# Message passing over sorted edges: order of the first loads, banks for turned edges and one-hots, and the way of the partition ends

**Trace summary.** How to read it: one execution, slowest core, us unless ns; L and a number is a source line. 1 busy time by engine, 2 the same in 40 slices (tenths; PEclk the granted TensorE clock), 3 DMA queues, 4 the chain that set the end, 5 groups by cost and what they waited for, 6 DMA issues and landing times.

```text
span 2103.9 us, 46263 instructions
## 1 busy us (share of the span) xinstructions
PE 1700.2 (81%) x13749; PEld 1604.1 (76%) x13749; DVE 1871.2 (89%) x3941; ACT 1743.2 (83%) x3134; POOL 1548.8 (74%) x1640
## 2 busy tenths in 40 slices
PE   5978878888788788788778878878878878878886
PEld 5867878777777777788777778778767768768776
DVE  3799999999899899899899899899988989989987
ACT  2788989888888888888888888888888888888884
POOL 5677777777777777777777777777777777777772
PEclk9989999999899899889889989989988998988998
DMA  8533433434334333433433433433433333343331
GB/s 235 168 106 99 142 99 103 138 98 138 103 98 131 110 98 111 130 98 106 135 98 99 143 97 98 143 98 98 130 111 98 113 128 98 107 135 98 99 101 27
DMA packets 106898, 240.21 MB, mean 114 GB/s; under 512 B 45851, under 2 KB 72603, under 8 KB 99840
## 3 DMA queue, kind: packets, MB, share of 16 engines
q0 software_dynamic: 52224, 107.06, 19.4%
q1 hardware_dynamic: 53516, 132.54, 18.0%
q10 hardware_dynamic: 1128, 0.25, 0.1%
HBM read 229.98 MB, written 9.74 MB: 114 GB/s over the span
## 4 chain that ended last, share of the span: by engine, by line
DVE 32%; POOL 22%; issue 16%; PE 16%; DMA 12%; DVEq 1%; SPq 0%; ACT 0%; POOLq 0%
POOL landing L754 22%; DMA landing<-xs_table,src_i 11%; DVE tbuf L1278 6%; DVE tbuf L1269 5%; DVE Z L1262 4%; DVE Z L1346 4%; PE ps_sum L897 4%; PE ps_z L880 4%; DVE onehot L1250 4%; PE ps_z L883 4%; DVE ps_dve L1309 2%; DVE logit L1284 1%; PE ps_edgeT L846 1%; DVE item_pen L1305 1%; DMA x_in<-in_x_dram 1%
## 5 line engine op out<-in xcount | busy, mean ns | idle before, releaser
L754 POOL DMA_INDIRECT landing<-xs_table,src_i x1600 | 1517.5, 948 | 497.5 <-issue 460.4
L880 PE MATMUL ps_z<-we_sb,edgeT 128*128 128x128 f32 x3264 | 693.1, 297 | 10.0 <-DVE bad L1208 6.1
L883 PE MATMUL ps_z<-xr_buf,onehotT 128*128 128x128 f32 x3264 | 679.1, 292 | 0.0
L897 PE MATMUL ps_sum<-Z,onehot 128*128 128x132 f32 x3200 | 466.3, 294 | 175.0 <-DVE Z L1346 121.2
L897 PEld LDWEIGHTS ps_sum<-Z,onehot 128*128 128x128 f32 x3200 | 406.8, 198 | 198.5 <-DVE Z L1346 137.0
L880 PEld LDWEIGHTS ps_z<-we_sb,edgeT 128*128 128x128 f32 x3264 | 546.2, 210 | 11.1 <-DVE bad L1208 6.2
L883 PEld LDWEIGHTS ps_z<-xr_buf,onehotT 128*128 128x128 f32 x3264 | 543.3, 209 | 0.0
L1051 ACT ACTIVATE tbuf<-Z 128x512 f32<-128x512 f32 x408 | 259.1, 635 | 221.7 <-DVE Z L1262 221.6
L1262 DVE TENSOR_TENSOR Z<-ps_z,landing 128x512 f32<-128x512 f32 x400 | 272.8, 682 | 110.8 <-DMA landing<-xs_table,src_i 107.0
L846 PE MATMUL ps_edgeT<-ident,landing 128*128 128x128 f32 x1632 | 273.2, 293 | 71.5 <-ACT edgeT L1021 66.2
L1250 DVE TENSOR_TENSOR onehot<-iota_f,ps_dve 128x512 f32<-128x512 f32 x408 | 273.4, 671 | 38.8 <-PE ps_sum L897 38.8
(11 more groups left out here) (131 smaller groups left out, 1111.9 us busy)
## 6 DMA issues: line engine op xcount, KB each, us to landing
landing<-in_edge_attr_dram SPq DMA_DIRECT2D x51, 2048.0 KB
landing<-xs_table,src_i POOLq DMA_INDIRECT x1600
x_in<-in_x_dram SPq DMA_DIRECT2D x51, 64.0 KB
xr_in<-xr_table SPq DMA_DIRECT2D x51, 64.0 KB
out_dram<-y_out SPq DMA_DIRECT2D x51, 64.0 KB
xr_buf<-xr_table SPq DMA_DIRECT2D x50, 64.0 KB
xs_table<-landing SPq DMA_DIRECT2D x2, 896.0 KB
Z<-in_x_dram SPq DMA_DIRECT2D x2, 672.0 KB
```

What stands on the lines that cost most here:

```text
L754: nc.gpsimd.indirect_dma_start(gath[b][:, t, :], None, table, bass.IndirectOffsetOnAxis(ap=src_i[:, b, t:t + 1], axis=0))\
L880: nc.tensor.matmul(ps_z[q][:, j, :], edgeT[:, q, j, :], we_sb[:, :], start=True, stop=False)
L883: mm = nc.tensor.matmul(ps_z[q][:, j, :], onehotT[:, q, j, :], xr_buf[:, b, :], start=False, stop=True)
L897: mm = nc.tensor.matmul(sums_of(w)[:, 0:ZC], OHv[:, b, t, :], Zv[:, b, t, :], start=(t == 0), stop=(t == T - 1))
```

**Old kernel.**

| what | value |
|---|---|
| time, median of 3 | 2104.54 us (2104.53 to 2105.12) |
| the profiled execution | 2105.83 us, span 2103.9 us |
| granted TensorE clock, mean | 0.906 |
| busy: PE / DVE / ACT / POOL | 1700.2 / 1871.2 / 1743.2 / 1548.8 us |
| gathers from the table (POOL, line 754) | x1600, 1517.5 us busy, mean 948 ns, 497.5 us idle before them |
| last gather's data landed, span's end | 2071.0 us, 2103.9 us |
| busy from 1000 to 2000 us: PE / DVE / ACT / POOL | 811.72 / 902.66 / 847.59 / 756.52 us |
| transposes of edges in window 0 (chain) | begin at 55.93, 61.84, 67.75, 73.67, 79.58 us |

**Reference program.**

```python
# N = 6250 nodes, E = 206250 edges, receivers (dst) sorted, D = 128, 4 heads of 32
sent   = x[src] @ Ws + Ws_b
e_att  = sent + edges @ We + We_b
recv   = x[dst] @ Wr + Wr_b
logits = mish(e_att + recv) . attn_w + attn_b          # one number per edge and head
w      = exp(logits - segment_max(logits, dst)[dst])
w      = w / segment_sum(w, dst)[dst]
out    = layernorm(x + segment_sum(w * e_att, dst))
```

**Modification.** The load of x's first 128 rows moves ahead of the loads of all of x. The receivers' row block of window 1 is made directly on TensorE, as that of window 0 was, so that window 1 does not read the table in memory; 8 batches of the receivers' table stay in window 0 and 5 go to window 1. Turned edges get two PSUM banks in place of one. Turned one-hots get one bank for two groups, and one copy by ScalarE for both. The first and last values of each partition are stored to memory and loaded back as rows by DMAs, which the queue of SP issues ahead of the window's load of edges; only the last window still turns them on TensorE. The search for unsorted receivers moves from window 1 to the end.

```diff
-SUM_NEXT = {5: [0], 6: [1], 7: [2, 3]}
+SUM_NEXT = {5: [0, 1], 7: [2, 3]}
 SUM_LAST = {0: [4], 1: [5], 2: [6], 3: [7]}
 SUM_END = {0: [4], 1: [5], 3: [6, 7]}
 WARM = {2: 6, 3: 10}
 NCONST = 3
 FIRST_T, FIRST_XR, BASES = 2, 4, 7
+XR_FIRST = {g: [g] for g in range(8)}
+XR_SECOND = {0: [8, 9], 1: [10, 11], 2: [12]}
...
+        far_dram = nc.dram_tensor("far_rows", [H, P, 2], F32).ap()
+        val_dram = nc.dram_tensor("val_rows", [H, P, 2], F32).ap()
...
-        ps_edgeT = ps("ps_edgeT", [P, GT, P])
-        ps_turned = [ps(f"ps_turned{i}", [P, 512]) for i in range(2)]
+        ps_edgeT = [ps(f"ps_edgeT{i}", [P, GT, P]) for i in range(2)]
+        ps_turned = ps("ps_turned", [P, 512])
...
+            def turn_far(w, b):
+
+                wait_apart(sp, prep, w * PREP + PREP, past_sp)
+                sp.dma_start(far_dram.rearrange("h p k -> p h k"), far_ends[:, b, :, :]).then_inc(far_stored, 16)
+
+            def items(w, b):
+
+                wait_apart(sp, far_stored, w * 16 + 16, past_sp)
+                if not isinstance(w, int) or w > 0:
+                    wait_apart(sp, seg, w * SEG, past_sp)
+                sp.dma_start(item_far[:, :, :], far_dram).then_inc(far_landed, 16)
+                wait_apart(sp, ends_ready, w + 1, past_sp)
+                sp.dma_start(val_dram.rearrange("h p k -> p h k"), ends_val[:, :, :]).then_inc(val_stored, 16)
+                wait_apart(sp, val_stored, w * 16 + 16, past_sp)
+                sp.dma_start(item_val[:, :, :], val_dram).then_inc(val_landed, 16)
+                if there(w + 2):
+                    wait_apart(sp, far_landed, w * 16 + 16, past_sp)
+                    turn_far(w + 1, 1 - b)
...
             def load(w, b, start):
-
+                wait_apart(sp, z_ready, at(w - 2, NG - 1), past_sp)
+                load_receivers(b, first_row(w))
+                wait_apart(sp, prep, (w - 1) * PREP, past_sp)
+                load_receiver_indices(b, start)
+                items(w - 2, b)
                 wait_apart(sp, edgeT_ps, at(w - 2, NG - 1), past_sp)
                 load_edges(b, start)
 
-                wait_apart(sp, z_ready, at(w - 2, NG - 1), past_sp)
-                load_receivers(b, first_row(w))
-
-                wait_apart(sp, prep, (w - 1) * PREP, past_sp)
-                load_receiver_indices(b, start)
...
+            sp.dma_start(x_in[:, 0, :], x[0:P, :]).then_inc(x_landed[0], 16)
...
-            sp.dma_start(x_in[:, 0, :], x[0:P, :]).then_inc(x_landed[0], 16)
             load_edges(0, 0)
...
                 store_columns(xs_dram, xs_stage, a, z, s_table)
+                if a == 0:
+                    sp.wait_ge(s_base, 2)
+                    load_own_x(1, first_row(1))
             sp.wait_ge(s_table, 16 * 2 * len(TABLE_STORES))
             load_edges(1, S - M)
+            next_senders(0, 1, 2 * S - M)
             for a, z in XR_STORES:
+                if a == 0:
+                    sp.wait_ge(edgeT_ps, at(0, NG - 1))
+                    load_edges(0, 2 * S - M)
+                    turn_far(0, 0)
+                    items(0, 0)
                 done = sum(a <= lo for lo, _ in BATCHES)
                 sp.wait_ge(s_xs, NB + done)
                 store_columns(xr_dram, xr_stage, a, z, s_xrtable)
             sp.wait_ge(s_xrtable, 16 * 2 * len(XR_STORES))
-            sp.wait_ge(s_base, 2)
-            load_receivers(1, first_row(1))
+            load_own_receivers(0, first_row(0))
+            load_own_receivers(1, first_row(1))
+            sp.wait_ge(z_ready, at(0, NG - 1))
+            load_receivers(0, first_row(2))
+            sp.wait_ge(prep, PREP)
+            load_receiver_indices(0, 2 * S - M)
...
+            items(W - 2, 1)
...
-            def turn(w, b, k, g, ends=None):
+            def turn(w, b, k, g):
 
                 a, n = GROUPS[g]
                 q = g % 2
                 if g == 0:
                     pe.wait_ge(edge_landed[b], k * 16 + 16)
-                wait(pe, edgeT_ready, at(w, g) - 1)
+                wait(pe, edgeT_ready, at(w, g) - 2)
                 if first(w) and g or second(w) and g == 0:
                     pe.wait_ge(senders_ready, at(w, g) - 1)
                 for j in range(n):
-                    tr = nc.tensor.transpose(ps_edgeT[:, j, :], edge_buf[:, b, a + j, :], ident[:, :])
+                    tr = nc.tensor.transpose(ps_edgeT[q][:, j, :], edge_buf[:, b, a + j, :], ident[:, :])
                 tr.then_inc(edgeT_ps, 1)
-                pe.wait_ge(onehot_ready, at(w, g))
-                wait(pe, onehotT_ready, at(w, g) - 2)
-                if ends:
-                    ends(q)
-                for j in range(n):
-                    tr = nc.tensor.transpose(turned(q)[:, j, :], halves(OHv[:, b, a + j, :]), ident_half[:, :])
-                tr.then_inc(onehotT_ps, 1)
+                if g % 2 == 0:
+                    pe.wait_ge(onehot_ready, at(w, g + 1))
+                    wait(pe, onehotT_ready, pair_at(w, g) - 1)
+                    for j in range(2 * n):
+                        tr = nc.tensor.transpose(turned[:, j, :], halves(OHv[:, b, a + j, :]), ident_half[:, :])
+                    tr.then_inc(onehotT_ps, 1)
...
+                    for m in xr_batches(w, g):
+                        receivers_times(m)
                     w1, b1, g1 = two_after(w, b, g)
-                    ends = None
-                    if g == 1 and there(w - 1):
-                        ends = far_to_row(w - 1, 1 - b)
-                    if g == 2 and there(w - 1):
-                        ends = maxima_to_row(w - 1)
                     if there(w1) and there(w):
-                        turn(w1, b1, k if w1 is w else (k + b if b else k), g1, ends)
-                    elif ends:
-                        last_ends(ends, g)
-                    if first(w) and 2 * g + 1 < NB:
-                        receivers_times(2 * g + 1)
+                        turn(w1, b1, k if w1 is w else (k + b if b else k), g1)
+                    if g == 1 and ending(w):
+                        last_ends((far_ends[:, 1 - b, :, 0], far_ends[:, 1 - b, :, 1]), g)
+                    if g == 2 and ending(w):
+                        last_ends((row_max[:, :, 0], row_max[:, :, T - 1]), g)
                     if g == 3 and ending(w):
                         maxima_back(w - 1)
                     for m in (SUM_END if ending(w) else SUM_LAST).get(g, []) if there(w - 2) else []:
...
-                    if g == 4 and second(w):
-                        count_unsorted()
-                        pe.wait_ge(s_flag, 1)
...
+            pe.wait_ge(base_ready, 1)
+            pe.wait_ge(x_landed[1], 16)
+            nc.tensor.transpose(ps_sum[:, 0:P], x_in[:, 1, :], ident[:, :]).then_inc(s_second_ps, 1)
             turn(0, 0, 0, 0)
             turn_senders(0)
+            pe.wait_ge(s_second_T, 1)
+            nc.tensor.matmul(ps_sum[:, 2 * P:3 * P], x_firstT[:, 1, :], wr_sb[:, :], start=True, stop=True)\
+                .then_inc(s_second_ps, 1)
             turn(0, 0, 0, 1)
...
+            def copy_onehotT(w, b, g):
+                act.wait_ge(onehotT_ps, pair_at(w, g))
+                wait(act, z_ps, at(w, g) - 3)
+                nc.scalar.copy(onehotT[:, g // 2 % 2, :, :], turned).then_inc(onehotT_ready, 1)
...
+                if there(w + 1):
+                    dve.wait_ge(seg, base + 3)
+                    nc.vector.tensor_copy(ends_val[:, :, :], row_max[:, :, 0:T:T - 1]).then_inc(ends_ready, 1)
...
-                dve.wait_ge(items_ready, w * 2 + 1)
+                if there(w + 1):
+                    dve.wait_ge(far_landed, w * 16 + 16)
+                else:
+                    dve.wait_ge(items_ready, 1)
...
-                    if g in (1, 2) and second(w):
-                        look_for_unsorted(g - 1)
                     if g == 4 and second(w):
-                        raise_flag()
                         last_rows()
+                    if g == 3 and not there(w) and not there(w - 1):
+                        look_for_unsorted(0)
+                        look_for_unsorted(1)
...
+            dve.wait_ge(s_second_ps, 2)
+            nc.vector.tensor_tensor(xr_buf[:, 1, :], ps_sum[:, 2 * P:3 * P], bias_r[:, :], ALU.add)\
+                .then_inc(s_second_xr, 1)
             run(dve, window)
+            raise_flag()
```

More of the change, by code:

```diff
@@ L114, in gat_kernel @@
         edgeT = sb("edgeT", [P, 2, GT, P])
-        onehotT = sb("onehotT", [P, 2, GT, P])
+        onehotT = sb("onehotT", [P, 2, 2 * GT, P])
         src_i = sb("src_i", [P, 2, T], I32)
@@ L121, in gat_kernel @@
         pen_tail = sb("pen_tail", [P, 2, T])
-        far_ends = sb("far_ends", [P, 2, 2, H])
+        far_ends = sb("far_ends", [P, 2, H, 2])
+        ends_val = sb("ends_val", [P, H, 2])
         logit = sb("logit", [P, 2, H, T])
@@ L156, in gat_kernel @@
         bias_r = sb("bias_r", [P, D])
-        x_firstT = sb("x_firstT", [P, P])
+        x_firstT = sb("x_firstT", [P, 2, P])
         attn_in = sb("attn_in", [P, HD])
```

(90 more changed lines are left out.)

19 lines of the change are left out of this document (7 added, 12 removed).

**Effect.** New time over old: 1.0069, so slower.

The changed kernel takes 2119.76 us (median of 8 runs, 2117.15 to 2122.76) against 2105.15 us for the kernel before on the same chip: ratio 1.0069, 95% interval 1.0058 to 1.008, so it is slower by 0.7%, or 14.6 us. The forecast was 2088 us. The profiled execution of the changed kernel took 2117.08 us with a span of 2115.3 us.

What follows compares the result with a forecast made beforehand. GpSimd, writing the gathers' descriptors, was taken to bound the kernel after the first 100 us. Gains of 8.5 us at the start and 7.5 us in window 0 sum to 16 us, giving 2088 us, range 2080 to 2099.

Steps and rivals of the forecast that it cites:

- What bounds the kernel: After the first 100 us: GpSimd, writing 1600 gather descriptors at 948 ns, bounds; time moves only if it finishes them earlier.
- Work saved in the middle windows buys nothing: Middle windows: halving ScalarE's one-hot copies, fewer transposes and two banks would gain no time.
- VectorE's 4 us of spare time per 40 us window: From 100 us on: VectorE needs 902.66 us of every 1000, leaving some 4 us spare per 40 us window.
- 8 to 9 us off the start: Start of window 0: loading x's first rows first shortens GpSimd's 12.2 us wait for products, saving 8 to 9 us.
- 5.1 us a group in window 0: Window 0: groups fall from 5.9 to about 5.1 us, returning 7 to 8 of GpSimd's 10.5 us wait.
- The ends will come in time: Each window: the ends' store and reload fit in the two groups, about 10 us, that VectorE leaves them.
- its one rival: Every window: late ends or edges push it past 40 us by perhaps 0.7 us, time about 2123 us; slower 0.06.
- The tail of 35 us stays: End of the kernel: the 35 us behind the last gather stay unchanged.

**Why the prediction was wrong.**

The forecast was a gain of 16 us, and the change cost 14.6 us. Some 10.5 us of the loss come from one PSUM bank and one copy for the one-hots of two groups, a part of the change that the prediction had put at nothing. A gain of 8.3 us at the start was real, and was lost again in window 1.

**What bounds the kernel.** It was said that GpSimd, which writes 1600 gathers of 0.95 us, bounds all windows after the start, and that the time moves only when it gets through them earlier or later. That held: it issued about 160 gathers per 200 us in both kernels from 400 to 2000 us. From the first gather of window 8 to the end of the last one it needed 1722.4 us before and 1726.2 us after, and the last gather ended at 2069.41 us before and at 2077.28 us after.

**"Work saved in the middle windows buys nothing": the step that failed, and the main cause.** True as far as it goes, but it took the bank changes as saved work alone. One bank for two groups' one-hots is a new dependence. TensorE may turn either group only when VectorE has written the one-hots of both, then turns eight in a row, and the sums that VectorE's next one-hots wait for come behind them. In windows 3 to 7 of the changed kernel the waits were:

```profile
PE ps_turned L896 <- DVE onehot L1276: 38.1, 20, 2.4
...
DVE onehot L1276 <- PE ps_sum L942: 6.1, 9, 1.9
...
DVE onehot L1276 <- issue: 1.9, 1, 1.9
```

In the kernel before, and in the changed kernel with one bank and one copy per group again, no matmul of TensorE waits for one-hots there, and VectorE's wait for sums was:

```profile
DVE onehot L1250 <- PE ps_sum L897: 4.9, 5, 1.6
```

```profile
DVE onehot L1276 <- PE ps_sum L941: 3.4, 5, 0.7
```

The windows took 38.8 us each against 37.6 before. With one bank and one copy per group again, and the single edge bank, they took 37.5 us and the kernel 2107.14 us, or 1.0022 of the kernel before; with the single edge bank but the pairs kept it took 2118.08 us, or 1.0072. So the pairing costs 0.5% (intervals 1.0012 to 1.0031 and 1.0055 to 1.0089), some 10.5 us of the 14.6, and the second edge bank nothing measurable. What of the pairing costs most, the wait for both one-hots, the eight transposes in a row or the one long copy, was not tried apart; the waits above point to the first.

The 38.8 us are a mean of two kinds of windows, which the granted clock of TensorE tells apart (us from VectorE's first add of the window to that of the next, and the share of full speed):

| window | changed kernel | both bank changes undone |
|---|---|---|
| 3 | 37.92 us, 1.00 | 37.54 us, 0.91 |
| 4 | 40.20 us, 0.92 | 37.50 us, 0.91 |
| 5 | 37.99 us, 1.00 | 37.51 us, 0.91 |
| 6 | 37.88 us, 1.00 | 37.50 us, 0.91 |
| 7 | 40.21 us, 0.92 | 37.52 us, 0.91 |

With the pairs kept and the edge bank alone undone it is the same: four of these windows took 37.9 us at 1.00 and one 40.2 us at 0.92. So a window with pairs takes 0.4 us more at the full clock, and 2.7 us more when the clock was lower in it, while without pairs a clock of 0.91 in every window still gave 37.5 us. A lower clock does not slow the windows by itself; the pairs leave TensorE no room for it. Here is how window 4 of the changed kernel loses 1.9 us, from its timeline (start, us, engine, line; idle time before it in brackets):

```profile
246.24 0.62 PE L896 MATMUL ps_turned<-ident_half,onehot 128*128 128x128 bf16 x8 [2.07 <-DVE onehot L1276]
...
249.58 1.06 PE L890 MATMUL ps_edgeT<-ident,landing 128*128 128x128 f32 x4
250.43 2.15 PE L942 MATMUL ps_sum<-Z,onehot 128*128 128x132 f32 x16
...
251.72 0.69 DVE L1276 TENSOR_TENSOR onehot<-iota_f,ps_dve 128x512 f32<-128x512 f32 x1 [1.93 <-issue]
```

TensorE idles 2.07 us for the pair's second one-hots and then has more than 5 us of work in one piece, in which its granted clock was 0.66 of full speed on average (246 to 251 us): for 3.4 of these 5 us it was at the lower of its two levels, 1.2 and 2.4 GHz. No run holds the clock at one level, so how much the pairs alone would cost is open beyond the 0.4 us of the windows at full clock. Over the whole run the clock was higher (0.948) than before (0.906), so a lower mean clock is not the cause. The Trainium skill (PSUM — Partial Sum Buffer, section "PSUM bank collisions raise a hardware error") says that TensorE and ScalarE must never be in one bank of the same partitions at once; by that rule the shared bank makes turning and copying of neighbouring pairs take turns. No run here shows a collision, and TensorE did not wait for that copy in windows 3 to 7, so this is not what cost.

**Slack that was read in the wrong place.** VectorE's 4 us of spare time per 40 us window were taken for a reserve. Up to window 12 there is no such reserve: VectorE and TensorE run their windows at 37.6 us to catch up with GpSimd. In the kernel before, a window's first add began 29 us after its first four gathers had been issued in window 2, 13 us in window 8 and 4 us from window 12 on. At window 8 GpSimd's allowed lead falls from 7 groups to 4. The changed kernel was then late enough that GpSimd stood 5.9 us; with the lead kept at 7 it did not stand, and the time was 1.0049 of the kernel before in place of 1.0069.

**"8 to 9 us off the start".** So much was to come from loading x's first rows ahead of the rest. The first copy of products came 3.5 us earlier (45.52 us against 49.00) and GpSimd's first wait fell from 12.2 to 8.6 us. The 9.4 us wait of TensorE for x's first rows did go. But VectorE, in order, then stood 8.1 us for the attention bias, which had been issued at 18.9 us and landed 12.4 us later while x, the edges and the gathers filled the DMA engines, and TensorE stood 6.2 us for VectorE. The term was mis-sized: the wait taken away had hidden another.

**"5.1 us a group in window 0".** So fast were the groups of window 0 to follow each other with five receiver batches gone, one copy for two groups' one-hots and a second edge bank. It was (83.61 - 45.52) / 7 = 5.44 us against (89.25 - 49.00) / 7 = 5.75 before. With both bank changes undone it was (81.80 - 43.74) / 7 = 5.44 us too, so the banks gave nothing there. Both terms together gave 8.3 us by the last gather of window 1, not 16.

**"The ends will come in time".** The prediction named the ends' round trip through memory as its one rival, priced at 0.7 us in every window, with a time of about 2123 us. That this lies near the measured 2119.76 us is luck: the round trip cost in window 1 only. There 4 KB stood 12.8 us behind 2 MB of edges and 1 MB of table, VectorE stood 9.9 us, and at its first add of window 2 the lead of 8.3 us was gone (140.38 us against 139.46). The pairs had a share in this: with one bank and one copy per group again that add came at 133.99 us. With the ends issued first the receiver indices of window 2 held VectorE 9.3 us in their place; with the indices issued early as well, and the bank changes undone, GpSimd's wait of 8.8 us went and the last gather came 7.2 us earlier. In the middle windows the rows come back in time: from 400 us on VectorE waited 0.4 us for them in all. The Trainium skill (DMA: Bandwidth & Descriptors, section "Issuing engines are not separate DMA queues") says that DMAs of every issuing engine run on the same 16 DMA engines and interleave. The trace agrees: the attention bias, which ScalarE's queue issued, took 12.4 us to land while SP's transfers and GpSimd's gathers filled the DMA engines. For two transfers from one queue the rows are those of the far values, which took 12.8 us behind the edges and 4.5 us when issued at 111.6 us.

**"The tail of 35 us stays".** The tail is the time from the last gather's end to the end of the span. It grew from 34.5 to 38.0 us. The search, two passes of 1.79 and 1.84 us, now stands on VectorE after the last messages; with it, the last window's denominators began 1.4 us after the last sum, where before they began at once. The last output row left VectorE 7.2 us before the span's end, not 5.5, with the raising of the flag between. Put into the last regular window alone, the search gained nothing (2119.59 us, 1.008 of the kernel before), as it held VectorE up by 2.4 us there. With the banks undone, the ends and indices first and search and flag earlier, the last gather ended 10.5 us earlier than before the change, and the kernel took 2097.61 us, 0.9979 (0.9966 to 0.9993) of the kernel before: a gain of some 4.7 us, not 16. The gain at the start was real, and three other parts of the change spent it.

**What to carry to other kernels.**

Merging two groups' buffers into one bank halves the copies, but it also makes the earlier group wait for the later group's producer; before counting the saved copies, ask which engine must now deliver sooner, and look at the windows in which that engine is still catching up, not at the average. An arrangement that just fits at an engine's full speed is dear in every stretch in which its clock is lower. A small transfer that an in-order engine needs soon goes ahead of the megabytes, and so does the next one behind it. Work moved "off the path" to the end of the kernel is on the path.

**What was not expected of the hardware.**

A clock at its lower level costs only where there is no slack: windows with paired one-hots took 37.9 us at a granted clock of 1.00 and 40.2 us at 0.92, and windows without pairs 37.5 us at 0.91.

A stall taken away showed the next one of nearly the same size twice: 9.4 us for x's first rows gave way to 8.1 us for the attention bias, and 9.9 us for the ends gave way to 9.3 us for the receiver indices. And the 4 KB of ends, written to memory in pieces of 8 bytes, raised the packets of the DMA queue of SP from 53516 to 106972. With them the gathers' share of the DMA engines' time rose from 19.4% to 23.9% for the same bytes (107.06 MB; 22.3% to 23.9% over the changed kernel and its six variants). No run takes these packets away alone. The gathers on GpSimd cost no more for it (949 ns against 948).
